# Cross-attention keys: projected transposed in blocks of four tiles and kept as float32, instead of projected row by row, transposed on TensorE and cut into three bf16 planes

**Profiler page.** One profiled execution on the slowest core, in us unless ns is written; L12 is line 12 of the kernel. 1 busy time (PEld: TensorE's weight loads), 2 busy tenths in 40 slices (PEclk: granted clock), 3 DMA queues, 4 the chain that ended last, 5 costly groups with the idle time before them and its releaser, 6 DMA issues. The chain is left out here.

```text
span 1390.0 us, 18492 instructions; the slowest of 8 cores (1370.0 to 1390.0 us)
## 1 busy us (share of the span) xinstructions
PE 1212.5 (87%) x6715; PEld 805.7 (58%) x6715; DVE 969.5 (70%) x1836; ACT 461.4 (33%) x724; POOL 512.0 (37%) x457
## 2 busy tenths in 40 slices
PE   6999999999989997998798999966888777878747
PEld 5576675675666775656575656733555453347622
DVE  6777586586686887657866546976878772768841
ACT  3242232232222232222132212214988891731011
POOL 2444343343344443323333333313656651051200
PEclk9899999899999998999899999988999997986769
DMA  9799997979848657514489995889999978985000
GB/s 264 214 242 229 242 237 231 241 215 253 198 107 247 127 133 209 128 46 107 106 282 250 245 293 128 226 177 281 322 323 323 324 250 269 331 262 173 1 5 4
DMA packets 186377, 286.53 MB, mean 206 GB/s; under 512 B 16360, under 2 KB 117352, under 8 KB 186160
## 3 DMA queue, kind: packets, MB, share of 16 engines
q1 hardware_dynamic: 165264, 232.48, 62.5%
q10 hardware_dynamic: 21024, 52.88, 11.8%
HBM read 219.62 MB, written 65.71 MB: 205 GB/s over the span
## 5 line engine op out<-in xcount | busy, mean ns | idle before, releaser
L347 PE MATMUL banks<-kv_w_hi,kv_ctxT_hi 128*128 128x512 f32 x808 | 346.9, 429 | 27.0 <-POOL kv_ctxT_lo L410 14.5
L347 PE MATMUL banks<-kv_w_hi,kv_ctxT_lo 128*128 128x512 f32 x808 | 327.7, 406 | 0.0
L347 PE MATMUL banks<-kv_w_lo,kv_ctxT_hi 128*128 128x512 f32 x808 | 327.2, 405 | 0.0
L425 POOL TENSOR_TENSOR kv_kn<-kv_kn,kv_ks 128x512 f32<-128x512 f32 (+1 forms) x101 | 106.0, 1049 | 377.0 <-DVE kv_kn L475 377.0
L347 PEld LDWEIGHTS banks<-kv_w_hi,kv_ctxT_hi 128*128 128x128 f32 x808 | 159.4, 197 | 94.3 <-issue 49.8
L403 ACT CAST kv_k<-kv_r 128x512 bf16<-128x512 f32 (+1 forms) x101 | 62.1, 615 | 384.1 <-DVE kv_r L483 384.1
L410 POOL TENSOR_TENSOR kv_ctxT_lo<-kv_ctxT,kv_ctxT_hi 128x512 fp32r<-128x512 f32 (+1 forms) x101 | 130.8, 1295 | 156.0 <-ACT kv_ctxT_hi L379 156.0
L347 PEld LDWEIGHTS banks<-kv_w_hi,kv_ctxT_lo 128*128 128x128 f32 x808 | 159.0, 197 | 36.5
L347 PEld LDWEIGHTS banks<-kv_w_lo,kv_ctxT_hi 128*128 128x128 f32 x808 | 160.1, 198 | 29.0 <-issue 1.0
L467 DVE TENSOR_TENSOR kv_kn<-banks,kv_bias 128x512 f32<-128x512 f32 (+1 forms) x101 | 69.4, 687 | 116.6 <-PE banks L347 116.3
L430 POOL TENSOR_TENSOR kv_k<-kv_r,kv_k 128x512 bf16<-128x512 f32 (+1 forms) x101 | 117.2, 1160 | 25.4 <-ACT kv_k L403 25.4
(11 more groups left out here) (400 smaller groups left out, 1854.8 us busy)
## 6 DMA issues: line engine op xcount, KB each, us to landing
kv_ctxT<-ctxT SPq DMA_DIRECT2D x50, 512.0 KB, 11.9
v_d<-kv_values SPq DMA_DIRECT2D x25, 1024.0 KB, 6.7
kA_d<-kv_k SPq DMA_DIRECT2D x50, 512.0 KB, 9.4
common<-ctxT SPq DMA_DIRECT2D x24, 1024.0 KB, 15.2
common<-ctx ACTq DMA_DIRECT2D x48, 512.0 KB
common<-kA_d SPq DMA_DIRECT2D x44, 512.0 KB, 13.2
ca_values<-v_d ACTq DMA_DIRECT2D x24, 544.0 KB, 8.7
kB_d<-kv_k SPq DMA_DIRECT2D x25, 512.0 KB, 11.6
```

Source lines behind the costliest of these rows:

```text
L347: last = self.env.nc.tensor.matmul(bank, a[:, c, :], b[:, c, f], start=c == 0 and m == 0, stop=c == ND - 1 and m == 2)
L425: nc.gpsimd.tensor_tensor(heads, heads, repeat(self.ks[j % 2][0:n, 0, :].rearrange("p (h a) -> p h a", a=1), 2, HD), ALU.mult).then_inc(se ...
```

**Starting point.**

- device time, median of three: 1388.32 us (1381.62 to 1476.76)
- profiled execution, span of its slowest core: 1390.0 us (the cores 1370.0 to 1390.0)
- busy over the span: PE 1212.5, DVE 969.5, ACT 461.4, GpSimd 512.0 us
- HBM: read 219.62 MB, written 65.71 MB

**Task.**

```python
H, hd = 16, 32
kv = (cond @ Wkv + bkv).reshape(1, -1, 2, H, hd)      # 12808 rows
k, v = (kv[:, :, 0], kv[:, :, 1])
...
q = _fq_sym(q, axis=-1)                               # scale = max|q| / 127 of each row and head
k = _fq_sym(k, axis=-1)
v = _fq_sym(v, axis=2)                                # one scale for each head and dimension
attn = jnp.einsum('bhqd,bhkd->bhqk', q, k)
attn = jax.nn.softmax(attn.astype(jnp.float32), axis=-1)
attn = _fq_unsigned(attn, axis=-1)
out = jnp.einsum('bhqk,bhkd->bhqd', attn, v)
```

**Change tried.** A group of four tiles now gives four key blocks of 128 output dimensions by 512 keys, each of 12 matmuls in which the weights are stationary and the context moves, so that the keys come out transposed. The split context is kept for two groups rather than three tiles. ScalarE adds the bias on the way out of PSUM into one of five float32 buffers; VectorE finds the scales with a reduction that transposes 32 by 32 blocks, spreads the scale and its inverse with two such transposes, multiplies and rounds; GpSimd multiplies back; one float32 tensor goes to HBM. TensorE's four transposes per tile and the cutting into three planes are gone. For the values, ScalarE writes the magnitudes of each tile and VectorE takes the running maximum, in place of one reduction over four tiles and one maximum. In the cross attention the scores of 1024 keys are made of two float32 matmuls of 512 columns, each over 64 rows of the array (the first 64 partitions for one half of the keys, the last 64 for the other), in place of four bf16 matmuls over 128 rows. There are 105 events, not 103, and the early scores are spread over the last four events.

```diff
-        self.kA_d = nc.dram_tensor("kA_d", [D, 2, KEYS], BF16, kind="Internal").ap()
-        self.kB_d = nc.dram_tensor("kB_d", [D * KEYS], BF16, kind="Internal").ap()
+        self.k_d = nc.dram_tensor("k_d", [NP, -(-KEYS // (4 * BANK)), 2, 2 * HD, 2 * BANK], F32, kind="Internal").ap()
...
-    LAG, AHEAD = 2, 2
+    AHEAD = 2
     FIRST = 3
-    EVENTS = KT + LAG
-    SPLITS, RAW = 3, 3
+    EVENTS = KT + 4
+    RAW = 3
+    KB = 5
+    BLOCK_AT = (0, 0, 1, 2)
...
+
+        self.blocks = [[] for _ in range(self.EVENTS + 2)]
+        for g in range(self.GROUPS):
+            for b in range(ND):
+                self.blocks[self.group(g)[-1] + self.BLOCK_AT[b]].append((g, b))
+        self.place = {block: i for i, block in enumerate(block for at in self.blocks for block in at)}
...
+    def padded(self, g):
+
+        return -(-self.width(g) // HD) * HD
...
+    def blocks_at(self, j):
+
+        return [(self.place[block], *block) for block in self.blocks[j]] if j >= 0 else []
...
-            for a in range(3):
-                dst = self.env.kA_d[:, a, k0:k0 + w] if a < 2 else third[:, at:at + w]
-                sp.dma_start(dst.rearrange("(g p) k -> p g k", p=P), self.k3[:, g % 2, a, :, 0:w]).then_inc(self.k_stored[g % 2], 16)
-
-    def tiles_stored(self, j):
-
-        return min(sum(self.group(g)[-1] < j - self.LAG for g in range(self.GROUPS)) * self.GT, KT)
-
-    def keys_stored(self, eng, tiles):
-
-        groups = -(-tiles // self.GT)
-        for i in range(2):
-            eng.wait_ge(self.k_stored[i], 48 * len(range(i, groups, 2)))
+        for i, g, b in self.blocks_at(j - 2):
+            sp.wait_ge(self.kd_ready, i + 1)
+            w, r, half, at = self.width(g), g // 4, g % 2, g % 4 // 2 * BANK
+            dst = self.env.k_d[2 * b:2 * b + 2, r, half, :, at:at + w]
+            sp.dma_start(dst, self.kb[i % self.KB][:, 0:w]).then_inc(self.k_stored[i % self.KB], 16)
...
+    def project_values(self, j):
+
+        g, cols = j // self.GT, self.in_group(j)
+        hi, lo, bank = self.c_hi[g % 2], self.c_lo[g % 2], self.vbank[j % 2]
         for c in range(ND):
             for m, (a, b) in enumerate(((hi, self.w_hi), (hi, self.w_lo), (lo, self.w_hi))):
                 if j == 0 and m == 0:
-                    self.env.nc.tensor.wait_ge((self.wk_ready, self.wv_ready)[side], c + 1)
-                last = self.env.nc.tensor.matmul(bank, a[:, c, :], b[:, c, f], start=c == 0 and m == 0, stop=c == ND - 1 and m == 2)
+                    self.env.nc.tensor.wait_ge(self.wv_ready, c + 1)
+                last = self.env.nc.tensor.matmul(bank[0:self.rows(j), :], a[:, c, cols], b[:, c, D:2 * D], start=c == 0 and m == 0, stop=c == ND - 1 and m == 2)
         return last
 
+    def project_keys(self, i, g, b):
+
+        hi, lo, w = self.c_hi[g % 2], self.c_lo[g % 2], self.padded(g)
+        for c in range(ND):
+            for m, (a, x) in enumerate(((self.w_hi, hi), (self.w_lo, hi), (self.w_hi, lo))):
+                if i == 0 and m == 0:
+                    self.env.nc.tensor.wait_ge(self.wk_ready, c + 1)
+                last = self.env.nc.tensor.matmul(self.kbank[i % 2][:, 0:w], a[:, c, b * P:(b + 1) * P], x[:, c, 0:w], start=c == 0 and m == 0, stop=c == ND - 1 and m == 2)
+        return last
+
     def tensor(self, pe, j):
-        nc, ident = self.env.nc, self.env.ident
         if j < KT:
             pe.wait_ge(self.lo_made, j + 1)
             if j >= 2:
-                pe.wait_ge(self.k_used, j - 1)
-            self.project(j, self.kbank[j % 2], 0).then_inc(self.k_full, 1)
-        t = j - self.LAG
-        if t >= 0:
-            pe.wait_ge(self.kd_ready, t + 1)
-            if t >= 1:
-                pe.wait_ge(self.r1_ready, t)
-            n = self.rows(t)
-            for g in range(ND):
-                last = nc.tensor.transpose(self.kTbank[:, g * P:g * P + n], self.kn[t % 3][0:n, g * P:(g + 1) * P], ident[0:n, 0:n])
-            last.then_inc(self.kT_full, 1)
-        if j < KT:
-            if j >= 2:
                 pe.wait_ge(self.v_ready, j - 1)
-            self.project(j, self.vbank[j % 2], 1).then_inc(self.v_full, 1)
+            self.project_values(j).then_inc(self.v_full, 1)
+        for i, g, b in self.blocks_at(j):
+            if i >= 2:
+                pe.wait_ge(self.k_out, i - 1)
+            self.project_keys(i, g, b).then_inc(self.k_full, 1)
...
+        n, g, k = t // self.LG, t // self.GT, self.rows(t)
+        act.wait_ge(self.raw_loaded[n % self.RAW], 16 * (n // self.RAW + 1))
+        if t % self.GT == 0 and g >= 2:
+            act.wait_ge(self.k_full, self.place[(g - 2, ND - 1)] + 1)
+        self.env.nc.scalar.copy(self.c_hi[g % 2][:, :, self.in_group(t)], self.raw[n % self.RAW][:, :, self.in_load(t)]).then_inc(self.hi_made, 1)
...
-        t = j - self.LAG
-        if t >= 0:
-            g, n = t // self.GT, self.rows(t)
-            if t % self.GT == 0 and g >= 2:
-                act.wait_ge(self.k_stored[g % 2], 48 * (g // 2))
-            act.wait_ge(self.kT_full, t + 1)
-            src = self.kTbank.rearrange("p (g k) -> p g k", g=ND)[:, :, 0:n]
-            nc.scalar.copy(self.k3[:, g % 2, 0, :, self.in_group(t)], src).then_inc(self.hi_ready, 1)
-            act.wait_ge(self.r1_ready, t + 1)
-            nc.scalar.copy(self.k3[:, g % 2, 1, :, self.in_group(t)], self.r1[:, :, 0:n]).then_inc(self.mid_ready, 1)
+        t = j - 1
+        if 0 <= t < KT:
+
+            n = self.rows(t)
+            act.wait_ge(self.v_ready, t + 1)
+            act.wait_ge(self.v_maxed, t + 1)
+            nc.scalar.activation(self.vabs[0:n, :].rearrange("p (a d) -> p a d", a=NP), self.vt[t // self.GT % 2][0:n, :, t % self.GT, :],
+                                 ACT.Abs).then_inc(self.v_abs, 1)
+        for i, g, b in self.blocks_at(j):
+            if i == 0:
+                act.wait_ge(self.bias_loaded, 16 * (1 + ND))
+            act.wait_ge(self.k_full, i + 1)
+            if i >= self.KB:
+                act.wait_ge(self.k_stored[i % self.KB], 16 * (i // self.KB))
+            nc.scalar.activation(self.kb[i % self.KB][:, 0:self.padded(g)], self.kbank[i % 2][:, 0:self.padded(g)], ACT.Identity,
+                                 bias=self.bk[:, b:b + 1]).then_inc(self.k_out, 1)
...
-        if j < KT:
-            n = self.rows(j)
-            heads = self.kn[j % 3][0:n, :].rearrange("p (h d) -> p h d", h=H)
-            pool.wait_ge(self.kn_ready, j + 1)
-            nc.gpsimd.tensor_tensor(heads, heads, repeat(self.ks[j % 2][0:n, 0, :].rearrange("p (h a) -> p h a", a=1), 2, HD), ALU.mult).then_inc(self.kd_ready, 1)
-        t = j - self.LAG
-        if t >= 0:
-            g, n = t // self.GT, self.rows(t)
-            pool.wait_ge(self.mid_ready, t + 1)
-            nc.gpsimd.tensor_tensor(self.k3[:, g % 2, 2, :, self.in_group(t)], self.r1[:, :, 0:n], self.k3[:, g % 2, 1, :, self.in_group(t)],
-                                    ALU.subtract).then_inc(self.lo_ready, 1)
+        for i, g, b in self.blocks_at(j - 1):
+            w = self.padded(g)
+            pool.wait_ge(self.kn_ready, i + 1)
+            nc.gpsimd.tensor_tensor(self.kb[i % self.KB][:, 0:w], self.kb[i % self.KB][:, 0:w], self.over_scale[i % 2][:, 0:w], ALU.mult).then_inc(self.kd_ready, 1)
...
+    def vector_keys(self, dve, i, g):
+
+        nc, st = self.env.nc, self.st
+        w = self.padded(g)
+        kb, n = self.kb[i % self.KB][:, 0:w], w // HD
+        scale, inv = self.ks[i % 2][:, 0, 0:n], self.ks[i % 2][:, 1, 0:n]
+        over_inv, over_scale = self.over_inv[:, 0:w], self.over_scale[i % 2][:, 0:w]
+        dve.wait_ge(self.k_out, i + 1)
+        st(nc.vector.tensor_reduce(scale, kb.rearrange("p (n k) -> p n k", k=HD), X, ALU.max, apply_absolute_value=True, apply_transpose=True))
+        st(nc.vector.tensor_scalar(scale, scale, 1.0 / 127.0, 1e-8, ALU.mult, ALU.max))
+        st(nc.vector.reciprocal(inv, scale))
+        nc.vector.transpose(over_inv, repeat(inv.rearrange("p (n a) -> p n a", a=1), 2, HD)).then_inc(self.step, 1)
+        st.n += 1
+        if i >= 2:
+            dve.wait_ge(self.kd_ready, i - 1)
+        st(nc.vector.transpose(over_scale, repeat(scale.rearrange("p (n a) -> p n a", a=1), 2, HD)))
+        st(nc.vector.tensor_tensor(kb, kb, over_inv, ALU.mult))
+        nc.vector.tensor_scalar(kb, kb, MAGIC, MAGIC, ALU.add, ALU.subtract).then_inc(self.kn_ready, 1)
...
         if j == 0:
-            dve.wait_ge(self.bias_loaded, 16)
-        t = j - 1
-        if 0 <= t < KT and t == self.group(t // self.GT)[-1]:
-
-            g, n, k = t // self.GT, self.rows(t), len(self.group(t // self.GT))
-            dve.wait_ge(self.v_ready, t + 1)
-            dve.wait_ge(self.v_maxed, g + 1)
-            top, acc = self.vtop[0:n, :], self.vacc[0:n, :]
-            st(nc.vector.tensor_reduce(top.rearrange("p (a d) -> p a d", a=NP), self.vt[g % 2][0:n, :, 0:k, :].rearrange("p a t d -> p a d t"), X, ALU.max,
-                                       apply_absolute_value=True))
```

(121 more changed lines are left out.)

100 lines of the change are left out of this document (41 added, 59 removed).

**Forecast.** TensorE was taken to bound the first 925 us and, after the change, the cross attention, which ends even. 1388 less 57 us in the projection gives 1331, with a few microseconds for events and overlap 1338 us; range 1302 to 1380.

**Effect.** New time over old: 1.0393, so slower.

The changed kernel takes 1446.9 us (1437.6 to 1452.41), 1.0393 times the kernel before (95% interval 1.0261 to 1.0524). 1338 us was forecast. The experiments were measured in three later sessions on different chips, each time with the kernel before beside them: 1384.85 us beside the first four, 1380.39 us beside the two with a split store, 1379.59 us beside the last. The profiled execution has a span of 1439.8 us, of which TensorE is busy 1268.0 us, VectorE 956.5, ScalarE 468.6 and GpSimd 454.3; HBM read 206.24 MB and wrote 52.59.

The account below looks back on a forecast made before the run.

Parts of the forecast that it names:

- The transposes' removal frees 42 us of TensorE in the projection: Projection: taking out four transposes per key tile saves TensorE 0.42 us a tile, 42 us over 101 tiles.
- The 23.6 us in which the transposes waited go too, and new waits cost only 8 us: Projection: most of the transposes' 23.6 us of waiting for VectorE's remainder goes; 8 us are given back for new waits.
- The clock: Projection: no term of its own; TensorE's granted clock was taken as before, 0.96.
- Two more events and a smaller overlap between the stages cost a few microseconds, 7 in the sum: Whole kernel: two extra events and less overlap between stages add a few microseconds, taking 1331 to 1338 us.
- The cross attention ends even: Cross attention: TensorE bounds it at 2.1 us a chunk, swallowing DMA's gain; 4 us lost, 4 us won at its start.
- the 57 us forecast for the projection: Projection: ends about 57 us earlier, from removed transposes and their waits, less 8 us for new waits.

**Why the prediction was wrong.**

**The main cause of the outcome is the shape of the keys' store.** Each block of keys, 128 partitions by 512 float32 numbers, goes to HBM in one transfer whose destination has the shape 2 x 64 x 512, because two pairs of heads lie apart there. In this form SyncE needs 2.5 us at the median to issue it and up to 13 us, against 0.5 and 1.0 for the key stores of the kernel before, and the transfers behind it suffer: the unchanged 1024 KB store of the values went from 7.1 to 14.1 us from issue to landing, at the median of all 25 on one core. With the store issued as two transfers of 64 partitions the kernel took 1353.81 us instead of 1446.9; with the keys laid out in HBM by blocks of 128, so that the store is one transfer with 128 outermost, it took 1361.58 us. These were measured in other sessions than the changed kernel, so the ratios to the kernel before beside each say it best: 0.9781 and 0.9866 instead of 1.0393, that is 85 and 73 us, more than the whole loss of some 55 us. The page "DMA: Bandwidth & Descriptors" of the Trainium skill states a rule that this fits, in the section on why a DMA increments its semaphore by 16 and not by 1: a transfer is spread over the largest number up to 16 of DMA engines that divides the slowest dimension of both its sides. By that rule the store of 2 by 128 runs on two engines, and both mended forms on 16. The traces agree: in the changed kernel each key store has only two late semaphore records (312 records for 104 stores, a third comes as the issue ends), and each transfer of both mended forms has 16. The shares that wait behind it are two as well: of the 16 records of a values' store the last two come 6.1 us after the fourteenth at the median, 0.3 us before the change, 0.3 and 0.1 in the mended forms.

**How a store off the critical path came to set it.** The chain is: SyncE stands in issuing; buffers come free late; ScalarE, which must write the next key block into one of five buffers, waits in place (64.5 us in eight waits on core 2, the longest 13.6); the first layer's softmax, among other work, queues behind it on ScalarE; and TensorE waits for a copy of ScalarE's once for 10.2 us and for the softmax once for 6.7. Expert weights that are loaded on the same queue came late too and cost it 6.2 us. These three are 23 of the 45 us by which TensorE's idle time in the projection rose (56 to 101 us). Issuing the store in two halves took ScalarE's waits to one of 12.9 us; more buffers, the other remedy, were not tried. Not all of the gain came back as waits, though: with the store in halves the projection of core 2 ended 67 us earlier, of which 22 us were idle time and 46 us TensorE's busy time, since the granted clock rose from 0.86 to 0.93.

The steps of the forecast one by one:

- *The transposes' removal frees 42 us of TensorE in the projection.* Borne out. With the store mended, TensorE's busy time there falls from about 843 to about 787 us on cores with the same clock of 0.96: 56 us. What beyond the transposes is in them was not separated.
- *The 23.6 us in which the transposes waited go too, and new waits cost only 8 us.* This is the step that failed. The new waits were priced from VectorE's load alone; the new store was put at nothing, although its destination is in the diff. Idle time rose by 45 us instead of falling by 16. Even with the store mended, in either form, it is 79 to 94 us against 56: some 30 us that were not foreseen. Their largest single entries are waits for VectorE in the first layer's steps (10.9 us in the self attention, 4.2 before; 8.8 us in the cross attention's renormalisation, 0.6 before) and for ScalarE's key blocks (8.8 us); which part of the change makes them was not tried.
- *The clock.* The forecast took the granted clock of before, 0.96 in the projection. In the changed kernel it was 0.84 to 0.87. It is a smaller part: with zero weights in the projection (1428.64 us), with the operands' roles as before (1418.43 us) and with dead transposes added (1427.17 us) it stood at 0.89 to 0.95, and these kernels still took 34 to 44 us more than the kernel before beside them (1384.85 us), 1.024 to 1.032 times its time instead of 1.039. So some 11 to 21 us of the loss went with the low clock, an estimate from single executions. What pulls it down stays open: three different edits raised it, and with the store mended it is at 0.93 to 0.96 with nothing else altered.
- *Two more events and a smaller overlap between the stages cost a few microseconds, 7 in the sum.* From the last value matmul to the value scales it took 27 us before and 43 after, and 39 to 42 with the store mended: 12 to 16 us more. This term was 5 to 9 us too small.
- *The cross attention ends even: the bytes saved are swallowed by float32 scores.* Wrong in size, in the kernel's favour. It takes 192 us instead of 211 (216 to 219 on most cores of before). TensorE does bound it, as forecast, but a chunk takes 1.89 us and not 2.1 (2.07 before), because the four score matmuls hold TensorE for 1.06 us and not for 1.35, and because TensorE is now busy 158.77 of 160 us where it had waited for keys.

Put together with the mended store: of the 57 us forecast for the projection there were 14 to 21 on this core (12 to 44 on all of them, at the median 25 and 28 in the two forms), 12 to 15 us went behind it where 7 were allowed, and the cross attention gave 17 to 19 where nothing was forecast. That the time with the store in halves, 1353.81 us, lies inside the forecast range of 1302 to 1380 is therefore luck in part: the gain over the kernel before beside it was 27 us and not 50, and much of it came from the stage that was to end even.

**What to carry to other kernels.**

When a change gives a transfer a new shape, read the outermost dimension of both sides before anything else: put the 128 partitions there, or issue one transfer for each half. A store that nobody waits for can still set the end, because whatever is issued behind it on the same queue lands late, buffers come free late, and an in-order engine that waits for a buffer keeps all its other work waiting. An unchanged transfer whose time to landing has doubled while the DMA engines are less busy is the mark to look for. And when TensorE's work and clock move a lot from one variant to the next while the end of the stage does not, the stage is bound elsewhere.

**What the runs showed of the hardware.**

- Issuing one transfer of 256 KB took SyncE 2.50 us at the median when the outermost dimensions of its source and destination were 128 and 2, and 0.34 us when both were 128. Its semaphore was complete 15.6 and 5.4 us after the issue began.
- A transfer with 128 outermost has 16 records of DMA engines on its semaphore, the one with 2 has two late ones; and a 16-share transfer issued among such stores had 14 of its shares done 6.1 us before the last two.
- Float32 matmuls on the two 64-row halves of the array overlap: two for each half, of 512 columns, held TensorE for 1.06 us. In series they would take 1.8 us at 0.45 us each, an estimate from the delta rule's float32 matmuls (sixteen on two halves of the array's columns in 3.65 us). The records of the two halves start 7 ns apart.
- For whole stretches the granted clock stood at 0.81, between TensorE's two levels: in 41 to 58% of the 10 us slices of the first 900 us of the changed kernel, depending on the core, and in 1 to 6% of those of the kernel before. The cores go by pairs (0 and 1, 2 and 3, and so on). The page "TensorE: Matmul & The Clock Gate" of the Trainium skill tells of a peak-current limiter that takes a die to 13/16 of its clock, which is 0.8125; this agrees in the level. In the run with the store in two halves and zero weights cores 6 and 7 had it in 29 and 28% of the slices while the other six had 1% at most. So zero weights, beside a context that is not zero, did not prevent it, and it took a pair of cores and not the whole die; in this the measurement differs from the page, and the measurement stands.
- After TensorE's wait of 6.7 us for the softmax the clock was at its lower level, 1.2 GHz (granted clock 0.50 from 300 to 308.7 us): in its timeline on core 2 of the changed kernel the matmuls start 0.43 us apart, and then 0.23.

```profile
308.80 0.63 PE L350 MATMUL banks<-kv_w_hi,kv_ctxT_hi 128*128 128x512 f32 x1
309.23 0.63 PE L350 MATMUL banks<-kv_w_lo,kv_ctxT_hi 128*128 128x512 f32 x1
...
310.36 0.40 PE L350 MATMUL banks<-kv_w_lo,kv_ctxT_hi 128*128 128x512 f32 x1
310.59 0.39 PE L350 MATMUL banks<-kv_w_hi,kv_ctxT_lo 128*128 128x512 f32 x1
```
